# Attention exponentials kept in their PSUM banks, and the low part of v made by GpSimd

## The edit

The exponentials of heads 0 to 14 are written over the scores in banks 0 to 3; those of head 15 still go to `prob`. TensorE waits for the previous head's sum before it writes new scores. The low part of v moves from VectorE, where it stood between two steps of the sum, to GpSimd, where it stands after the low parts of the q and k weights; the low part of q stays between the second and the third step of the sum. VectorE waits for that low part before it writes `v_sum` anew. For the last head VectorE still makes both parts of v.

```diff
+        def probs(u, j):
+            return prob[:, j, :] if u == LAST else ps[j][:, :]
...
+            def v_lo(u):
+                pool.wait_ge(s_vhi, u + 1)
+                pool.tensor_tensor(v_hl[:, u % SLOTS, LO, :], v_sum[:, :], as_f32(v_hl[:, u % SLOTS, HI, :]),
+                                   ALU.subtract).then_inc(s_vlo, 1)
...
             for u in range(LAST):
                 if u + 2 < HEADS:
                     split_wqk(u + 2)
+                if u:
+                    v_lo(u - 1)
...
-                    act.activation(prob[:, j, :], ps[j][:, :], ACT.Exp, bias=neg_max[:, j:j + 1],
+                    act.activation(probs(u, j), ps[j][:, :], ACT.Exp, bias=neg_max[:, j:j + 1],
                                    accum_out=row_sum[:, j:j + 1]).then_inc(s_prob, 1)
...
-                        ins = dve.tensor_scalar(prob_sum[:, :], prob[:, j, :], inv_sum[:, j:j + 1], None, ALU.mult)
+                        ins = dve.tensor_scalar(prob_sum[:, :], probs(u, j), inv_sum[:, j:j + 1], None, ALU.mult)
                     else:
-                        ins = dve.scalar_tensor_tensor(prob_sum[:, :], prob[:, j, :], inv_sum[:, j:j + 1], prob_sum[:, :],
+                        ins = dve.scalar_tensor_tensor(prob_sum[:, :], probs(u, j), inv_sum[:, j:j + 1], prob_sum[:, :],
                                                        ALU.mult, ALU.add)
...
             def scale_v(u):
                 dve.wait_ge(s_vraw, u + 1)
                 dve.wait_ge(s_sum, u + 1)
+                if u:
+                    dve.wait_ge(s_vlo, u)
...
-                if u == 0:
-                    sum_probs(u, [None, lambda: q_lo(1)])
-                else:
-                    sum_probs(u, [lambda: v_lo(u - 1), lambda: q_lo(u + 1)] if u < LAST else [])
+                sum_probs(u, [None, lambda: q_lo(u + 1)] if u < LAST else [])
...
                 pe.wait_ge(s_qlo, u + 1)
                 pe.wait_ge(s_klo, u + 1)
+                if u:
+                    pe.wait_ge(s_psum, u)
```

More of the change, by code:

```diff
@@ L164, in adaln_block @@
         s_psum, s_sumhi, s_sumlo, s_sum = sem("s_psum"), sem("s_sumhi"), sem("s_sumlo"), sem("s_sum")
-        s_vraw, s_vsum, s_vhi, s_vlo, s_vlo_pool = (sem("s_vraw"), sem("s_vsum"), sem("s_vhi"), sem("s_vlo"),
-                                                     sem("s_vlo_pool"))
+        s_vraw, s_vsum, s_vhi, s_vlo = sem("s_vraw"), sem("s_vsum"), sem("s_vhi"), sem("s_vlo")
         s_e, s_acc, s_before = sem("s_e"), sem("s_acc"), sem("s_before")
@@ L378, in _ @@
                     split_wo(h)
-            pool.wait_ge(s_vhi, LAST)
-            pool.tensor_tensor(v_hl[:, (LAST - 1) % SLOTS, LO, :], v_sum[:, :], as_f32(v_hl[:, (LAST - 1) % SLOTS, HI, :]),
-                               ALU.subtract).then_inc(s_vlo_pool, 1)
+            v_lo(LAST - 1)
             split_h(1, slice(0, HALF))
@@ L788, in _ @@
             dve.tensor_scalar(wide[:, :], square_max[:, :], NARROW, None, ALU.is_ge).then_inc(s_wide, 1)
-            dve.wait_ge(s_vlo_pool, 1)
             scale_v(LAST)
@@ L792, in _ @@
             dve.tensor_copy(v_hl[:, LAST % SLOTS, HI, :], v_sum[:, :]).then_inc(s_vhi, 1)
-            v_lo(LAST)
+            dve.wait_ge(s_vhi, HEADS)
+            dve.tensor_tensor(v_hl[:, LAST % SLOTS, LO, :], v_sum[:, :], as_f32(v_hl[:, LAST % SLOTS, HI, :]),
+                              ALU.subtract).then_inc(s_vlo, 1)
             def accumulate_last(t):
@@ L1158, in _ @@
             pe.wait_ge(s_wolo, LAST)
-            pe.wait_ge(s_vlo_pool, 1)
+            pe.wait_ge(s_vlo, LAST)
             for t in (0, 1):
@@ L1166, in _ @@
             pe.matmul(ps[BANK_WIDE][0:1, 0:1], wide[:, :], ones[:, :], start=True, stop=True).then_inc(s_widemm, 1)
-            pe.wait_ge(s_vlo, LAST)
+            pe.wait_ge(s_vlo, HEADS)
             pe.wait_ge(s_wolo, HEADS)
```

## The program it belongs to

```python
h = layernorm(x) * (1 + ca) + sa
q, k, v = split(h @ w_qkv)                       # 16 heads of 128
probs = softmax(q @ k.T / sqrt(128))             # 512 x 512 per head
x = x + ga * ((probs @ v) @ w_o)
h = layernorm(x) * (1 + cb) + sb
x = x + gb * (silu(h @ Wg.T) * (h @ Wu.T)) @ Wd.T
...
```

## The kernel as it stood

| | |
|---|---|
| time, median of 3 runs | 341.57 us (339.42 to 342.28) |
| span of the profiled execution, slowest core | 336.9 us (the 8 cores: 330.6 to 336.9) |
| PE busy | 317.1 us, 94% |
| DVE busy | 236.4 us, 70% |
| ACT busy | 175.4 us, 52% |
| POOL busy | 139.0 us, 41% |
| PE waiting for DVE's q_hl (L655), by the table of waits | 6.6 us in 4 waits, longest 2.8 us |
| PE waiting for DVE's k_hl (L660) and POOL's sum_hl (L376) | 0.4 us and 0.6 us |
| POOL waiting for ACT's sum_hl (L444) and for ACT's w_hl (L408) | 43.5 us and 30.9 us |
| mean granted TensorE clock of the 8 cores | 0.958 to 0.971 |

### Profiler output for the unedited kernel

The page is one execution under the profiler, slowest core; times in us unless marked ns, Lnnn a source line. Parts: engine busy times, 40 slices in busy tenths (PEclk is TensorE's granted clock), DMA queues, the critical chain, the costliest instruction groups (busy, mean ns, idle before and its releaser), DMA issues.

```text
span 336.9 us, 4196 instructions; the slowest of 8 cores (330.6 to 336.9 us)
## 1 busy us (share of the span) xinstructions
PE 317.1 (94%) x1454; PEld 264.3 (78%) x1454; DVE 236.4 (70%) x377; ACT 175.4 (52%) x335; POOL 139.0 (41%) x116
## 2 busy tenths in 40 slices
PE   6799999898998999999799999999999999999994
PEld 5798877686876888888578888888787898788883
DVE  3669889978787589598869577595786975533325
ACT  3143585476464657554655857556594423625210
POOL 0435384697285646463635646356340110000003
PEclk9657999999998999999979999999999999999999
DMA  7995442336959334760606241200000007542003
GB/s 182 303 282 167 129 121 69 93 78 168 318 183 283 109 111 126 218 201 19 192 26 220 70 149 33 62 2 33 0 1 2 0 0 197 207 158 96 0 1 128
DMA packets 12551, 39.90 MB, mean 118 GB/s; under 512 B 1776, under 2 KB 1776, under 8 KB 12016
## 3 DMA queue, kind: packets, MB, share of 16 engines
q1 hardware_dynamic: 12528, 39.60, 38.3%
HBM read 38.55 MB, written 1.05 MB: 118 GB/s over the span
## 4 chain that ended last, share of the span: by engine, by line
PE 65%; DVE 14%; ACT 8%; DMA 7%; issue 3%; POOL 1%; SPq 1%; DVEq 0%; ACTq 0%; POOLq 0%
PE bank L882 58%; ACT prob L437 5%; DVE prob_sum L649 4%; DMA wo_raw<-wo 3%; DMA w_int<-wmod_cols 2%; DVE v_hl L669 2%; DMA w_int<-wffn 2%; DVE prob_sum L647 2%; PE bank L1004 2%; PE bank L898 2%; PE bank L953 1%; DVE silu L686 1%; DVE q_hl L655 1%; ACT w_hl L408 1%; PE bank L1100 1%
## 5 line engine op out<-in xcount | busy, mean ns | idle before, releaser
L882 PE MATMUL bank<-hT_hl,w_hl 128*128 128x512 f32 (+1 forms) x676 | 158.5, 390 | 7.3 <-DVE q_hl L655 6.6
L882 PEld LDWEIGHTS bank<-hT_hl,w_hl 128*128 128x128 f32 x676 | 126.3, 193 | 34.6 <-issue 8.3
L322 POOL TENSOR_TENSOR w_hl<-wqkv_raw,w_hl 128x512 fp32r<-128x512 f32 x48 | 67.3, 1417 | 47.2 <-ACT w_hl L408 30.9
L649 DVE SCALAR_TENSOR_TENSOR prob_sum<-prob,inv_sum,prob_sum 128x512 f32<-128x512 f32 x48 | 49.8, 1038 | 0.7
L882 PE MATMUL bank<-wo_hl,v_hl 128*128 128x512 f32 x208 | 50.0, 390 | 0.0
L437 ACT ACTIVATE prob<-bank,neg_max 128x512 f32<-128x512 f32 x64 | 43.1, 686 | 12.8 <-DVE neg_max L633 12.8
L882 PE MATMUL bank<-k_hl,q_hl 128*128 128x512 f32 x192 | 46.3, 390 | 0.5 <-DVE k_hl L660 0.4
L633 DVE TENSOR_REDUCE neg_max<-bank 128x1 f32<-128x512 f32 x64 | 42.8, 689 | 5.5 <-PE bank L882 5.5
L882 PEld LDWEIGHTS bank<-wo_hl,v_hl 128*128 128x128 f32 x208 | 38.9, 188 | 8.1
L882 PEld LDWEIGHTS bank<-k_hl,q_hl 128*128 128x128 f32 x192 | 35.9, 188 | 8.7 <-issue 1.3
L376 POOL TENSOR_TENSOR sum_hl<-prob_sum,sum_hl 128x512 fp32r<-128x512 f32 x15 | 19.3, 1289 | 43.5 <-ACT sum_hl L444 43.5
(11 more groups left out here) (114 smaller groups left out, 380.2 us busy)
## 6 DMA issues: line engine op xcount, KB each, us to landing
w_int<-wffn SPq DMA_DIRECT2D x18, 768.0 KB, 6.3
wqkv_raw<-wqkv SPq DMA_DIRECT2D x15, 512.0 KB, 4.4
wqkv_raw<-wqkv SPq DMA_DIRECT2D x18, 256.0 KB, 3.2
wo_raw<-wo SPq DMA_DIRECT2D x16, 256.0 KB, 5.8
hF<-wmod_rows SPq DMA_DIRECT2D x3, 1024.0 KB, 7.5
w_int<-wmod_cols SPq DMA_DIRECT2D x4, 512.0 KB, 9.7
res<-x SPq DMA_DIRECT2D x4, 256.0 KB, 4.5
w_int<-wmod_rows SPq DMA_DIRECT2D x1, 1024.0 KB, 15.5
```

The source lines that it names most:

```text
L322: return pool.tensor_tensor(w_hl[:, h % 2, LO, cols], wqkv_raw[:, h % 2, a, :, :].rearrange("p k n -> p (k n)"), as_f32(w_hl[:, h % 2, HI, ...
L649: ins = dve.scalar_tensor_tensor(prob_sum[:, :], prob[:, j, :], inv_sum[:, j:j + 1], prob_sum[:, :], ALU.mult, ALU.add)
L882: ins = pe.matmul(out_, lhsT_hl(left), rhs_hl(right), start=start and n == 0, stop=stop and n == len(passes) - 1)
```

## A guess before measuring

TensorE was taken to bound the attention stage where it isn't made to wait. Of about 9.8 us recoverable (7.3 and some 2.5), 8 were counted: 341.57 - 8 = 333.5 us, range 330.5 to 338.5.

## Timing with the edit

Change in run time: -3.4%.

| | before | after |
|---|---|---|
| time, median of 5 runs | 341.57 us (339.42 to 343.62) | 330.87 us (327.7 to 334.49) |
| span of the profiled execution, slowest core | 336.9 us | 329.0 us |
| PE busy | 317.1 us, 94% | 317.4 us, 96% |
| DVE busy | 236.4 us, 70% | 212.9 us, 65% |
| POOL busy | 139.0 us, 41% | 150.6 us, 46% |

The change made the kernel faster: ratio 0.9661, 95% interval 0.9614 to 0.9707. On another chip it was 0.9709 (0.9669 to 0.9750).

A forecast was written before the change was run, and what follows sets the result against it.

The forecast's parts named there:

- TensorE bounds the attention stage, apart from its waits for q's low part: Attention stage: TensorE busy throughout from 225 to 240 us, with 68 matmuls at full clock; idle in two earlier stretches.
- About 9.8 us could come back: TensorE, attention stage: 7.3 us for 33 matmuls missing in two stretches, plus some 2.5 us of waits in other units.
- 8 of the 9.8 come back, since DMA and ScalarE keep the exponentials late: Attention stage: only 8 of the 9.8 us counted as gain, since exponentials stay late in some units.
- 1.68 us from v's low part and 0.3 us a step from the kind of operand: VectorE's path to q's low part: v's low part leaves it, 1.68 us; a PSUM operand saves about 0.3 us a step.
- The slow first step coming down to about 0.7 us: VectorE's sum: its first step, 1.62 us in the long wait, falls to about 0.7 us, 0.9 less.
- q's low part releases the scores: End of VectorE's path into TensorE's wait: after q's low part come the scores; some 2.6 to 2.9 us saved before it.
- TensorE's new wait for the sum is free: TensorE before new scores: the added wait costs nothing, since k's low part already stood behind the sum on VectorE.
- GpSimd has room for 1.3 us a unit: GpSimd: gains about 1.3 us of work a unit, against 43.5 us idle ahead of the sums' low parts.
- GpSimd's order makes the kernel slower: GpSimd's queue, units 2 to 8: late deliveries stall TensorE 1 us more in each, about 348 us; slower by over 1%: 0.04.

## Looking back

### Why the kernel got faster, and why the prediction fell short

The main cause is that the exponentials in PSUM take VectorE's sum out of the way of GpSimd. Before, the sum's second to fourth steps had both operands in SBUF, and those that began while a GpSimd operation was running took 1143 to 1790 ns in place of 752; they delayed q's low part, and TensorE waited 6.6 us for it. With the exponentials written into the banks and v's low part left on VectorE, no step that reads a bank took over 754 ns, that wait fell to about 1 us, and the kernel ran at 0.974 of its time before, on two chips alike. With v's low part moved to GpSimd and the exponentials left in SBUF, it took 336.5 and 338.2 us beside 337.6 to 339.3 us before. The counter-test: with GpSimd's work on the q, k and v weights cut short, the unchanged steps in SBUF took 779 ns in the mean instead of 1038, and the kernel 324.7 and 326.4 us (the products of q, k and v lacked a term, and the weights' low parts were ready sooner, so this is clean for the durations and not for the time).

The Trainium skill, page "SBUF — State Buffer", section "Who interferes with whom", says that a VectorE instruction with two SBUF inputs shares a read interface with GpSimd instructions that read SBUF, and that whichever comes first holds it for the whole instruction while the other blocks; one with at most one SBUF input, outside the modes that use two ports, doesn't contend. The traces agree: the 124 steps that began during a GpSimd operation took 1143 to 1790 ns, the 8 that began before one took 750 to 753 ns, and with one operand in PSUM all 360 took 740 to 754 ns.

The prediction was 333.5 us, with a range of 330.5 to 338.5, 8.1 us under the kernel before. Measured were 330.87 us, and by the ratio 0.9661 it is 330.0 us (341.57 x 0.9661), just under the range: the right direction, but too small a gain. The steps that failed are the two sizes: how much could come back, and how much of it would. Point by point:

- *TensorE bounds the attention stage, apart from its waits for q's low part*: right; of 6.6 us of such waits at most 0.4 us is left on any core.
- *About 9.8 us could come back*: mis-sized, and the first reason why the time came out lower. Over 35 to 235 us the kernel before did 836 matmuls in 192.30 us of busy time on its slowest core; with GpSimd's weight work cut short it was 890 in 200.00. That is 7.7 us of idle time and (192.30 - 836 x 200.00 / 890) = 4.4 us in which it was busy but slower, 12.1 together. The same piece of work, from the sums of head 0 to those of head 13, gives nearly the same: 188.6 us before (46.54 to 235.10) and 177.0 us with that work cut short (44.38 to 221.35), 11.6 us less. The prediction had 6.6 us of waits for q's low part and 3.1 us of lower clock. What it left out is 1.1 us of other idle time (0.6 us for the sum's low part and 0.4 us for k's are in it) and 1.3 us of slower busy time. The granted clock accounts for about 3.3 of the 4.4 us (0.89 in the windows 105 to 120 and 165 to 180 us, 1.00 in all others from 30 to 240 us); the rest isn't explained.
- *8 of the 9.8 come back, since DMA and ScalarE keep the exponentials late*: too cautious, and worked out from no row. The change returned 11.6 us by the first ratio (341.57 x 0.0339) and 9.9 by that of a second chip (338.55 x 0.0291). The path from the sum's first step to the end of q's low part got 2.4 us shorter (2.1 against 4.6), and of the four waits of up to 2.8 us at most 0.4 us was left on any core, whatever DMA and ScalarE did. The one profiled execution shows less than the ratios, 7.9 us between the slowest cores' spans (336.9 to 329.0), but its granted clock was lowered in stretches that the same kernel on a second chip doesn't have (last section).
- *1.68 us from v's low part and 0.3 us a step from the kind of operand*: the sum was about right, the attribution wrong. 1038 ns was the mean of steps at 752 and steps near 1.7 us, so there was no such price of an SBUF operand, but a stretch that came where GpSimd was busy. In the longest wait itself the second step took 0.7 us already, and nothing was to be had from it. v's low part itself takes 0.68 us and owed its 1.68 to the same cause; moved alone, it lengthened the steps to a mean of 1396 ns. The slow first step coming down to about 0.7 us was right: 0.75.
- *q's low part releases the scores*: wrong, at no cost to the sum. The waits ended in the v projection, which shares q's bank.
- *TensorE's new wait for the sum is free*: right, no core of any profile shows TensorE waiting for prob_sum.
- *GpSimd has room for 1.3 us a unit*: nearly right. Its new operations took 19.5 us in all over 15 units, and they aren't free: with the operation cut to 8 columns the ratio was 0.9637, against 0.9661 and 0.9709 for the whole change on two other chips. That is 0.8 to 2.4 us of 338, only roughly, since it is across chips.
- *GpSimd's order makes the kernel slower*: the direction of this danger was real, its size wasn't: one wait for the sum's low part, of 1.1 to 2.7 us on six of eight cores, not 1 us in each of seven units. And the move isn't its only cause: with the exponentials in PSUM alone it was 0.5 to 2.3 us on five cores, behind the same 13 us load of wo. On one chip the move added 0.8 us to this wait in the mean of the cores and took 1.0 us from those for q's low part; that fits the 0.8 to 1.0 us between the two kernels' times, which is all that the move brought.

### What to carry to other kernels

Where a mean is far above what the same operation takes elsewhere, look at min, median and max before pricing it: two populations point to an interference, and moving work to the interfering engine can undo itself. If VectorE and GpSimd must run side by side, keep at least one of the operands of VectorE's critical operations in PSUM, here by writing an activation back into the bank it was read from, or let VectorE's operation begin first. Price what could come back over a fixed piece of work in the whole stage, not from its worst windows.

### What the runs showed of the hardware

- ScalarE's exponential from a bank back into the bank took 660 ns, into SBUF 686 ns.
- The sum's first step, one operand times a column, takes 487 ns at the median from SBUF but 751 ns from PSUM; the move costs it 0.26 us where GpSimd is idle, and spares it up to 0.9 us where it isn't (1624 ns before). The Trainium skill, page "VectorE: DVE Perf Modes", section "Why PSUM operands drop a tier", says that the double-rate mode for float32 needs both SBUF read ports and that a PSUM operand rules it out; the trace agrees with the direction (487 against 751).
- GpSimd's own operations were stretched too: the weights' low parts took 1417 ns in the mean before and 1312 after, and up to 1831 ns where a VectorE operation with two SBUF operands had begun first.
- TensorE's granted clock was 0.97 to 0.98 over 35 to 235 us before, on all eight cores, 0.97 to 1.00 after, and 1.00 on all eight where almost no wait was left. Before, it fell where TensorE waited: 0.89 in the two windows with its longest waits, of 1.4 and 2.8 us on the slowest core. In the profiled execution after, it also fell where TensorE was busy throughout: to 0.89 to 0.96 over 35 to 60 us on all eight cores, and to 0.85 between 120 and 135 us on two. The same kernel on a second chip had 1.00 in both stretches on all eight cores, and on its slowest core fell only between 90 and 105 us, to 0.89, where TensorE waited 3.1 us. So those falls belong to that execution or its chip and not to the kernel. What sets them is open.
